# An expert layer's routing by tanh on ScalarE, two of seven GpSimd sums on VectorE, and another step order

## Chip, cores and metric

The kernel runs on the 8 cores of one Trainium2 chip. Each core takes 4 of the 32 sequences, and the cores exchange nothing. The metric is the device time of the slowest core in microseconds; lower is better.

## What is computed

Two transformer blocks, one behind the other, on x of 32 x 256 x 128 in fp32:

```python
x = _layernorm(x + attention_A(x))                 # 16 heads of 8, rotary, all keys, bias
y = x + attention_B(layernorm(x, ln1_w))  # 16 heads of 8, causal
y = y + moe_mlp(layernorm(y, ln2_w))
x = _layernorm(x + y)

def moe_mlp(x, router_w, w1, w2):                  # E = 8 experts, K = 2, F = 256
    probs = softmax(x @ router_w)
    rw, sel = top_k(probs, K)
    rw = rw / rw.sum(axis=-1, keepdims=True)
    h = gelu(einsum('nc,ecf->enf', x, w1e), approximate=False)
    y_all = einsum('enf,efc->nec', h, w2e)         # all experts, for every token
    return (take(y_all, sel) * rw).sum(axis=1)
```

Here attention_A and attention_B stand for the two attentions. The weight of a chosen expert is exp(logit) over the sum of the two chosen exponentials. For two experts with a difference d = second logit - best logit this is a logistic function: 0.5 - 0.5 tanh(d / 2) for the best and 0.5 + 0.5 tanh(d / 2) for the second.

## The kernel before

A core's 4 sequences are units 0 to 3; a unit is 256 tokens, two tiles of 128. For each unit the work is cut into steps of three stages: A (first attention), B (second attention), M (expert layer), and W for weights and constants. A string, ORDER (lines 41 to 74), lists all steps, written out by hand. Each of the five engines walks this same list in its own block and does its part of each step, in that order; semaphores keep the data right. So a step's place sets its place on every engine that has a part in it, and on the SP queue, which issues the DMAs of the steps "pack", "mt", "load" and "end". The function places (line 100) walks the list as well and gives each step its PSUM banks, the least recently used ones; TensorE waits until the bank's last reader is done.

In stages A and B a unit has 8 chunks of scores. Step "max" makes scores on TensorE and their row maxima on VectorE (lines 812 and 815); "mt" turns the maxima and sends them by DMA into the rows of a second product; "exp" makes the scores again and the exponentials on ScalarE (line 523); in stage B GpSimd then masks them (line 436); "pv" is the product with the values. "Ut", "ot", "proj" finish the attention, with the norm's statistics on VectorE (stats_of, line 730) and the power -1/2 on GpSimd (line 447); "z" normalises (line 743) and "in" transposes the result for the next stage and splits it into a high and a low fp16 part (lines 503 and 785).

Stage M, for unit u:

- "logits": the router product on TensorE, a copy to SBUF on ScalarE (line 530).
- "rank": VectorE finds the best logit, every logit's fall below it (line 850), and every expert's rank from all pairs (lines 849 to 853). GpSimd then raises e to the fall (line 460, a pow of 16 elements).
- "route": VectorE keeps the two best, sums them, takes the reciprocal and multiplies (lines 857 to 861): the gate.
- "up 0" to "up 3", four chunks of 512 of the 2048 hidden features: three fp16 products on TensorE, two gelus on ScalarE (line 540 in fp32 into hid_f, line 541 in fp16 into hid), and the low part, hid_f minus hid, on GpSimd (line 426, chunks 0 and 2 of units 0 to 2) or on VectorE (line 867, the others). There are two hid_f buffers: ScalarE waits for the low part of the chunk before the last one.
- "down 0" and "down 1", one for each tile: products on TensorE for all 8 experts; VectorE multiplies by the gate into tmp (line 752, 8 x 128 elements), GpSimd adds the 8 experts by three halvings (line 467) and adds the residual (line 468). There are two tmp buffers. The very last tile is summed on VectorE, in two halves ("down 3 1" and "rest", lines 881 to 889).
- "out": statistics of the sum; "end": the last norm and the output DMA.

"W busy" are six products on constants with no reader, which keep TensorE at work.

Of the kernel before, what the change touches and what calls it, by code (L numbers as in the profile page):

```python
# [46 lines left out]
A exp 0 5 | A pv 0 0 | A pack 2 | A max 1 3 | A exp 0 6 | A max 1 4 | A pv 0 1 | A max 1 5 | A exp 0 7 | A max 1 6
W vals 1 | A mt 1 0 | A pv 0 2 | A max 1 7 | A pv 0 3 | W vals 2 | A split 1 | A max 2 0 | A exp 1 0 | A exp 1 1
A mt 1 1 | A pack 3 | A ut 0 | A split 2 | A exp 1 2 | A max 2 1 | A ot 0 | A max 2 2 | W vals 3 | A xpb 0 | A xpb 1
A v 3 | A split 3 | A max 2 3 | A exp 1 3 | A proj 0 | A pv 1 0 | A exp 1 4 | A exp 1 5 | W load 4 | A max 2 4  # L50
A pv 1 1 | A mt 2 0 | A max 2 5 | A exp 1 6 | A exp 1 7 | A max 2 6 | A z 0 | A max 2 7 | A pv 1 2 | A exp 2 0
A max 3 0 | B in 0 | A pv 1 3 | A max 3 1 | A exp 2 1 | W load 5 | A mt 2 1 | A exp 2 2 | B pack 0 | A ut 1
A exp 2 3 | A max 3 2 | A max 3 3 | A ot 1 | B qk 0 | A proj 1 | A exp 2 4 | A pv 2 0 | A mt 3 0 | A exp 2 5
A max 3 4 | A exp 2 6 | W load 6 | A pv 2 1 | A max 3 5 | A max 3 6 | W load 7 | A exp 2 7 | A pv 2 2 | A max 3 7
A pv 2 3 | A exp 3 0 | A z 1 | B max 0 0 | A mt 3 1 | A exp 3 1 | A ut 2 | B max 0 1 | B in 1 | A ot 2 | A exp 3 2
B max 0 2 | B max 0 3 | B qk 1 | A exp 3 3 | A exp 3 4 | A xpb 2 | A xpb 3 | A pv 3 0 | B max 0 4 | A exp 3 5
A proj 2 | A exp 3 6 | A pv 3 1 | B max 0 5 | A exp 3 7 | B max 0 6 | B pack 1 | A pv 3 2 | A z 2 | A pv 3 3
B mt 0 0 | W load 8 | B max 0 7 | B max 1 0 | A ut 3 | W split 3 | W busy 7 | B mt 0 1 | B exp 0 0 | A ot 3 | B in 2
B v 0 | B exp 0 1 | A proj 3 | B exp 0 2 | B exp 0 3 | B max 1 1 | B qk 2 | B exp 0 4 | B pv 0 0 | B max 1 2
B exp 0 5 | B max 1 3 | B v 1 | A z 3 | B pv 0 1 | B max 1 4 | B in 3 | B exp 0 6 | B max 1 5 | B exp 0 7 | W load 9  # L60
B max 1 6 | B pack 2 | B max 1 7 | B v 2 | B qk 3 | B mt 1 0 | B max 2 0 | B max 2 1 | B pv 0 2 | W split 4
B max 2 2 | B pack 3 | B pv 0 3 | B mt 1 1 | B exp 1 0 | B max 2 3 | B ut 0 | B exp 1 1 | B v 3 | B max 2 4
B exp 1 2 | B mt 2 0 | B max 2 5 | B ot 0 | B exp 1 3 | B max 2 6 | B exp 1 4 | B max 2 7 | B exp 1 5 | B proj 0
B pv 1 0 | B exp 1 6 | B exp 1 7 | B max 3 0 | B pv 1 1 | B mt 2 1 | B exp 2 0 | B max 3 1 | B z 0 | B exp 2 1
B pv 1 2 | B max 3 2 | B exp 2 2 | B max 3 3 | B pv 1 3 | B exp 2 3 | B max 3 4 | B exp 2 4 | B max 3 5 | B ut 1
# [902 lines left out]
```

## Time and profile before

| | |
|---|---|
| median of 3 runs | 197.0 us (195.86 to 197.55) |
| profiled execution, own time | 197.73 us |
| its span, slowest core | 196.0 us (cores 192.5 to 196.0) |
| TensorE matmul busy | 160.5 us (82%) |
| VectorE busy | 164.3 us (84%) |
| ScalarE busy | 116.2 us (59%) |
| GpSimd busy | 121.5 us (62%) |
| mean granted TensorE clock, slowest core | 0.936 |

The span runs from the first to the last instruction of the core; the own time has what lies around it as well. In the views PE is TensorE, DVE is VectorE, ACT is ScalarE, POOL is GpSimd, and L460 is line 460 of the kernel. A busy share is a mean over stages with different limits, so the rows below are taken by stage where they can be.

### The profile page before, as it was taken

How to read it: one execution, taken by the hardware profiler on the slowest of the kernel's cores; microseconds unless marked ns; L12 is line 12 of the kernel's file. 1: busy time of each engine (PE TensorE's matmuls, PEld its weight loads, DVE VectorE, ACT ScalarE, POOL GpSimd, SP SyncE). 2: the span in 40 equal slices, each digit the busy share in tenths (PEclk: the TensorE clock that was granted, in tenths of full speed). 3: DMA queues.
4: the chain of work that ended last, by engine and by line, in shares of the span. 5: the costliest groups of instructions: out<-in, count | busy, mean ns of one | idle time of the engine just before them, and what ended most of it. 6: DMA issues, size and time to landing. Idle time of an engine off the chain costs nothing.

```text
span 196.0 us, 4991 instructions; the slowest of 8 cores (192.5 to 196.0 us)
## 1 busy us (share of the span) xinstructions
PE 160.5 (82%) x2009; PEld 103.9 (53%) x2009; DVE 164.3 (84%) x297; ACT 116.2 (59%) x182; POOL 121.5 (62%) x149
## 2 busy tenths in 40 slices
...
DVE  7495989999999987999998976879994674899594
...
DMA packets 12089, 7.67 MB, mean 39 GB/s; under 512 B 1953, under 2 KB 11938, under 8 KB 12066
## 3 DMA queue, kind: packets, MB, share of 16 engines
q1 hardware_dynamic: 11778, 7.02, 12.7%
...
q14 instruction: 7, 0.06, 0.1%
...
## 4 chain that ended last, share of the span: by engine, by line
DVE 37%; PE 27%; POOL 16%; issue 7%; ACT 7%; DMA 4%; POOLq 0%; ACTq 0%; DVEq 0%
DVE mx L812 9%; PE psum L666 8%; DVE mx L815 7%; POOL tmp L467 5%; PE psum L622 4%; POOL hid L426 4%; PE psum L650 4%; DMA pt<-in_w_a 3%; DVE hid L867 3%; DVE z L743 3%; ACT pt L523 3%; PE psum L548 3%; PE psum L626 3%; POOL odds L460 2%; PE psum L553 2%
## 5 line engine op out<-in xcount | busy, mean ns | idle before, releaser
L523 ACT ACTIVATE pt<-psum 128x1024 f32<-128x1024 f32 (+1 forms) x64 | 56.4, 914 | 9.0 <-PE psum L650 8.3
L812 DVE TENSOR_REDUCE mx<-psum 128x4 bf16<-128x1024 f32 x32 | 37.3, 1217 | 1.0 <-PE psum L622 1.0
L815 DVE TENSOR_REDUCE mx<-psum 128x6 bf16<-128x768 f32 x32 | 29.5, 952 | 4.4 <-PE psum L626 4.3
L666 PE MATMUL psum<-pt,v 128*32 128x256 f32 (+1 forms) x512 | 30.4, 358 | 0.8 <-ACT pt L523 0.8
L447 POOL TENSOR_TENSOR rstd<-ve,halfc 128x2 f32<-128x2 f32 (+1 forms) x11 | 10.0, 907 | 31.1 <-DVE ve L835 29.5
L436 POOL TENSOR_SCALAR_AFFINE_SELECT pt<-pt 128x512 f32<-128x512 f32 x32 | 21.0, 672 | 11.1 <-ACT pt L523 10.5
L548 PE MATMUL psum<-xs,w1s 128*128 128x256 f16 x192 | 24.4, 285 | 2.2 <-ACT hid L541 2.2
L548 PE MATMUL psum<-w2s,hid 128*128 128x128 f16 x384 | 22.3, 219 | 3.6 <-DVE hid L867 3.6
L622 PE MATMUL psum<-qk 31*128 31x256 f16 (+1 forms) x256 | 23.1, 267 | 1.3 <-ACT pt L523 0.7
L548 PEld LDWEIGHTS psum<-w2s,hid 128*128 128x128 f16 x384 | 21.6, 98 | 4.3 <-issue 3.4
L540 ACT ACTIVATE hid_f<-psum 128x1024 f32<-128x1024 f32 x16 | 16.4, 1028 | 12.2 <-POOL hid L426 9.2
L467 POOL TENSOR_TENSOR tmp<-tmp 128x512 f32<-128x512 f32 (+2 forms) x21 | 20.9, 994 | 4.2 <-DVE tmp L752 2.8
L650 PE MATMUL psum<-qk 32*128 32x256 f16 (+1 forms) x256 | 20.5, 259 | 2.4 <-DVE xs L785 1.0
L548 PEld LDWEIGHTS psum<-xs,w1s 128*128 128x128 f16 x192 | 19.1, 102 | 5.4 <-ACT hid L541 2.4
L666 PEld LDWEIGHTS psum<-pt,v 128*32 128x32 f32 x512 | 13.8, 109 | 11.6 <-issue 4.0
L867 DVE TENSOR_TENSOR hid<-hid_f,hid 128x1024 f16<-128x1024 f32 x10 | 13.6, 1370 | 6.5 <-ACT hid L541 6.5
L541 ACT ACTIVATE hid<-psum 128x1024 f16<-128x1024 f32 x16 | 16.4, 1026 | 0.0
L426 POOL TENSOR_TENSOR hid<-hid_f,hid 128x1024 f16<-128x1024 f32 x6 | 13.9, 2308 | 2.7 <-ACT hid L541 2.6
L410 POOL TENSOR_TENSOR qs<-rot 128x256 f16<-128x256 f32 x7 | 5.3, 751 | 14.8 <-DVE rot L794 14.8
L622 PEld LDWEIGHTS psum<-qk 31*128 31x128 f16 x256 | 7.7, 93 | 11.9 <-issue 3.8
L650 PEld LDWEIGHTS psum<-qk 32*128 32x128 f16 x256 | 6.8, 92 | 12.7 <-issue 4.5
L460 POOL TENSOR_TENSOR odds<-ec,fall 128x16 f32<-128x16 f32 x4 | 12.7, 3175 | 1.2 <-DVE fall L850 1.1
...
## 6 DMA issues: line engine op xcount, KB each, us to landing
...
qk<-mt SPq DMA_DIRECT2D x16, 4.0 KB
...
```

Source lines behind the costliest of these rows:

```text
L426: pool.tensor_tensor(hid[u % 2][:, 1, chunk, :], hid_f[c % 2][:, :, :], hid[u % 2][:, 0, chunk, :], ALU.subtract).then_inc(pool_low, 1)
L436: pool.affine_select(out=blocks, in_=blocks, pattern=[[0, 2], [0, 2], [1, P]], compare_op=ALU.is_ge, fill=0.0, base=0, channel_multiplier= ...
L460: pool.tensor_tensor(odds[u][:, :, :], ec[:, :, :], fall[u][:, :, :], ALU.pow).then_inc(odds_done, 1)
L467: link(pool.tensor_tensor(t[:, 0:half, :], t[:, 0:half, :], t[:, half:2 * half, :], ALU.add))
L523: act.activation(pt[pt_at[at] % PT_SLOTS][:, :, 0:n], src, ACT.Exp, scale=SCALE).then_inc(a_free, 1)
L548: last = pe.matmul(dst, wide(a), moving(b), start=start and n == 0, stop=stop and n == 2)
L622: last = pe.matmul(ps[:, to:to + keys], qk[u][g:g + DATA, q, 0, qt * P:(qt + 1) * P], qk[u][g:g + DATA, q, 1, 0:keys], start=s == "A" or q ...
L650: last = pe.matmul(ps[:, to:to + T - start], qk[u][g:g + GROUP, q, 1, kt * P:(kt + 1) * P], qk[u][g:g + GROUP, q, 0, start:T], start=True, ...
L666: last = pe.matmul(ps[32 * j:32 * j + 32, start:T], v[u][:, kt, 2 * (J * (q // 2) + j) + q % 2, :], probs, start=kt == 0 and q % 2 == 0, s ...
L812: dve.tensor_reduce(mx[u][:, 1:3, heads], ps[:, :].rearrange("p (h t n) -> p t h n", t=TILES, h=2), AX.X, ALU.max).then_inc(d_free, 1)
L815: dve.tensor_reduce(mx[u][:, :, heads], blocks, AX.X, ALU.max).then_inc(d_free, 1)
L867: dve.tensor_tensor(hid[u % 2][:, 1, chunk, :], hid_f[c % 2][:, :, :], hid[u % 2][:, 0, chunk, :], ALU.subtract).then_inc(vector_low, 1)
```

## The change

- Routing. GpSimd's pow is gone, with its constant. VectorE's rank now also picks the second expert's fall (a multiply of rank = 1 with the fall, and a reduction, into drop), and turns the rank into -0.5 or +0.5 (and more), scaled. A new step, "lean", is a tanh of drop / 2 on ScalarE. The route on VectorE is two tensor_scalars, one for each tile, and a multiply that keeps the two best.
- Sums. Of the seven tile sums of GpSimd, those of (unit 2, tile 1) and (unit 3, tile 0) are made on VectorE: one reduction over the experts, read with a stride, and an add.
- Order. The whole list is written anew, with the four "lean" steps in it. In stage M, "proj 2" now stands behind "up 0 0", "in 2" behind "up 1 0", "in 3" ahead of "down 0 1", "down 2 0" ahead of "up 3 3", and "W busy 7" has moved there from stage B. In stage A, packs, loads, v and masks change places.

The diff, with the list cut to its beginning and its stage M:

```diff
--- before.py
+++ after.py
@@ -20,7 +20,7 @@
 CHUNKS = QUADS * 2
 BANK = 512
 NF = E * F // P
-CONSTS = 2 + 2
+CONSTS = 2 + 1
 HALF = H // 2
 UPS = 4
 MSCALE = 64.0
@@ -39,38 +39,39 @@
...
-W split 0 | W busy 0 | A pack 0 | A in 0 | W load 0 | W busy 1 | W split 1 | A qk 0 0 | W busy 2 | A in 1 | A qk 0 1
-A qk 1 0 | A qk 1 1 | W bias 0 | W split 2 | A in 2 | A v 0 | A in 3 | W load 1 | A max 0 0 | A max 0 1 | A max 0 2
-A split 0 | W busy 3 | A max 0 3 | A qk 2 0 | A pack 1 | A qk 2 1 | W busy 4 | A mt 0 0 | A max 0 4 | W busy 5
...
-B mt 3 0 | M in 0 | B exp 2 5 | B pv 2 0 | B max 3 6 | B exp 2 6 | B exp 2 7 | B pv 2 1 | B max 3 7 | M rank 0
-B exp 3 0 | M logits 0 | B exp 3 1 | B pv 2 2 | B mt 3 1 | B pv 2 3 | B ot 1 | B exp 3 2 | B exp 3 3 | B ut 2
-B proj 1 | B ot 2 | M route 0 | B z 1 | B exp 3 4 | B exp 3 5 | B pv 3 0 | B exp 3 6 | B exp 3 7 | B proj 2
-M up 0 0 | M in 1 | B pv 3 1 | B pv 3 2 | B z 2 | M up 0 1 | B pv 3 3 | M logits 1 | M up 0 2 | B ut 3 | M rank 1
-M in 2 | M up 0 3 | B ot 3 | M up 1 0 | B proj 3 | M up 1 1 | M rank 2 | M logits 2 | B z 3 | M up 1 2 | M down 0 0
-M down 0 1 | M in 3 | M up 1 3 | M up 2 0 | M rank 3 | M route 1 | M up 2 1 | M logits 3 | M up 2 2 | M down 1 0
-M up 2 3 | M down 1 1 | M up 3 0 | M route 2 | M up 3 1 | M up 3 2 | M route 3 | M up 3 3 | M down 2 0 | M down 2 1
-M out 0 | M out 1 | M down 3 0 | M down 3 1 | M end 0 | M out 2 | M end 1 | M rest 3 | M end 2 | M out 3 | M end 3
+A split 0 | W split 0 | W busy 0 | A pack 0 | A in 0 | W split 1 | W busy 1 | W vals 0 | W vals 1 | W load 0
+A qk 0 0 | W vals 2 | A in 1 | A qk 0 1 | A qk 1 0 | A v 0 | A split 1 | W load 1 | W busy 2 | W split 2 | A in 2
+W load 2 | A in 3 | A qk 1 1 | W bias 0 | A v 1 | A max 0 0 | A max 0 1 | A pack 1 | A split 2 | A max 0 2
...
+A max 2 7 | A exp 2 0 | A z 0 | A v 3 | A pv 1 3 | A max 3 0 | A xpb 3 | A pack 3 | A exp 2 1 | A ut 1 | A mt 2 1
...
+M logits 0 | B ot 1 | B exp 3 0 | B mt 3 1 | B exp 3 1 | B pv 2 2 | B pv 2 3 | B exp 3 2 | M rank 0 | M lean 0
+B proj 1 | B exp 3 3 | B ut 2 | B z 1 | M route 0 | B exp 3 4 | B exp 3 5 | B pv 3 0 | B exp 3 6 | B ot 2
+B exp 3 7 | M up 0 0 | B proj 2 | M in 1 | M up 0 1 | B z 2 | B pv 3 1 | B pv 3 2 | B pv 3 3 | M logits 1 | M up 0 2
+B ut 3 | M rank 1 | M up 0 3 | B ot 3 | M up 1 0 | M lean 1 | M in 2 | B proj 3 | M rank 2 | B z 3 | M up 1 1
+M logits 2 | M up 1 2 | M down 0 0 | M in 3 | M lean 2 | M up 1 3 | M down 0 1 | M rank 3 | M up 2 0 | M logits 3
+M route 1 | M up 2 1 | M up 2 2 | M route 2 | M down 1 0 | M up 2 3 | M down 1 1 | M up 3 0 | W busy 7 | M up 3 1
+M up 3 2 | M down 2 0 | M up 3 3 | M route 3 | M down 2 1 | M down 3 0 | M out 0 | M down 3 1 | M out 1 | M lean 3
+M end 0 | M out 2 | M end 1 | M rest 3 | M end 2 | M out 3 | M end 3
@@ -150,6 +151,8 @@
 
     vector_lows = {x for x in steps if x[1] == "up" and (x[2] == UNITS - 1 or x[3] % 2 == 1)}
 
+    vector_sums = {(UNITS - 2, 1), (UNITS - 1, 0)}
+
     x_v = x.rearrange("(n t p) c -> n p t c", t=TILES, p=P)
     out_v = out.rearrange("(n t p) c -> n p t c", t=TILES, p=P)
 
@@ -187,7 +190,6 @@
         big = sb("big", [P, P], f16)
         ropes = sb("ropes", [P, 2, T])
         masks = sb("masks", [P, P], f16)
-        ec = sb("ec", [P, TILES, E])
         ties = sb("ties", [P, E, E])
 
 
@@ -231,9 +233,10 @@
         rank = each("rank", [P, TILES, E])
         best = sb("best", [P, TILES])
         fall = each("fall", [P, TILES, E])
-        odds = each("odds", [P, TILES, E])
-        total = sb("total", [P, TILES])
-        wts = sb("wts", [P, TILES])
+        second = sb("second", [P, TILES, E])
+        drop = each("drop", [P, TILES])
+        lean = each("lean", [P, TILES])
+        share = each("share", [P, TILES, E])
         gate = each("gate", [P, TILES, E])
 
         psum = ctx.enter_context(nc.psum_tensor("psum", [P, BANKS * BANK], f32))
@@ -263,8 +266,8 @@
         stats_done = {s: sem(f"stats_done_{s}") for s in "ABM"}
         rstd_done = {s: sem(f"rstd_done_{s}") for s in "ABM"}
         z_done = {s: sem(f"z_done_{s}") for s in "AB"}
-        ranked, odds_done, gate_done = sem("ranked"), sem("odds_done"), sem("gate_done")
-        summed = sem("summed")
+        ranked, lean_done, gate_done = sem("ranked"), sem("lean_done"), sem("gate_done")
+        pool_summed = sem("pool_summed")
         out_done = sem("out_done")
 
         stats_last, rstd_last, out_last = sem("stats_last"), sem("rstd_last"), sem("out_last")
@@ -314,6 +317,10 @@
             mine = step in vector_lows
             ups = [x for x in steps if x[:2] == step[:2] and (x in vector_lows) == mine]
             return vector_low if mine else pool_low, ups.index(step) + 1
+
+        def pool_sums(k):
+
+            return sum(divmod(n, TILES) not in vector_sums for n in range(k))
 
         def max_chunk(c):
 
@@ -383,7 +390,6 @@
                     link(last)
             last.then_inc(ident_made, 1)
             pool.memset(halfc[:, :, :], -0.5).then_inc(consts, 1)
-            pool.memset(ec[:, :, :], float(np.e)).then_inc(consts, 1)
             pool.wait_ge(ident_made, 1)
 
             for s, step, *args in steps:
@@ -455,18 +461,15 @@
                     pool.wait_ge(x1_done, u + 1)
                     pool.tensor_tensor(x12[u][:, :, :], x2[u][:, :, :], x1[u][:, :, :], ALU.add).then_inc(x12_done, 1)
                     pool.wait_ge(x12_done, u + 1)
-                if step == "rank":
-                    pool.wait_ge(ranked, u + 1)
-                    pool.tensor_tensor(odds[u][:, :, :], ec[:, :, :], fall[u][:, :, :], ALU.pow).then_inc(odds_done, 1)
-                if step == "down" and at != LAST_TILE:
+                if step == "down" and at != LAST_TILE and (u, args[1]) not in vector_sums:
                     i = args[1]
                     n = TILES * u + i
                     pool.wait_ge(d_free, d_done("M", "down", u, i))
                     t = tmp[n % 2]
                     for half in (4, 2, 1):
                         link(pool.tensor_tensor(t[:, 0:half, :], t[:, 0:half, :], t[:, half:2 * half, :], ALU.add))
-                    pool.tensor_tensor(acc[u][:, i, :], t[:, 0, :], x12[u][:, i, :], ALU.add).then_inc(summed, 1)
-                    pool.wait_ge(summed, n + 1)
+                    pool.tensor_tensor(acc[u][:, i, :], t[:, 0, :], x12[u][:, i, :], ALU.add).then_inc(pool_summed, 1)
+                    pool.wait_ge(pool_summed, pool_sums(n + 1))
 
         @block.scalar
         def _(act):
@@ -528,6 +531,9 @@
                     act.activation(ut[s][:, args[1] // 2, :], ps[:, 0:T], ACT.Copy).then_inc(a_free, 1)
                 if step == "logits":
                     act.activation(lg[u][:, :, :], ps[:, 0:TILES * E].rearrange("p (t e) -> p t e", e=E), ACT.Copy).then_inc(a_free, 1)
+                if step == "lean":
+                    act.wait_ge(ranked, u + 1)
+                    act.activation(lean[u][:, :], drop[u][:, :], ACT.Tanh, scale=0.5).then_inc(lean_done, 1)
                 if step == "ot":
                     act.activation(ot[u][:, :], ps[:, 0:T], ACT.Copy).then_inc(a_free, 1)
                 if step == "up":
@@ -847,18 +853,21 @@
                     others = lg[u][:, :, :].unsqueeze(2).to_broadcast([P, TILES, E, E])
                     dve.tensor_reduce(best[:, :], lg[u][:, :, :], AX.X, ALU.max)
                     link(dve.tensor_tensor(ahead[:, :, :].rearrange("p (t e) o -> p t e o", e=E), others, mine, ALU.subtract))
-                    dve.tensor_tensor(fall[u][:, :, :], lg[u][:, :, :], wide(best[:, :]), ALU.subtract).then_inc(ranked, 1)
+                    dve.tensor_tensor(fall[u][:, :, :], lg[u][:, :, :], wide(best[:, :]), ALU.subtract)
                     link(dve.tensor_tensor(ahead[:, :, :].rearrange("p (t e) o -> p t e o", e=E), ahead[:, :, :].rearrange("p (t e) o -> p t e o", e=E),
                                            ties[:, :, :].unsqueeze(1).to_broadcast([P, TILES, E, E]), ALU.is_ge))
                     link(dve.tensor_reduce(rank[u][:, :, :].rearrange("p t e -> p (t e)"), ahead[:, :, :], AX.X, ALU.add))
+                    link(dve.scalar_tensor_tensor(second[:, :, :], rank[u][:, :, :], 1.0, fall[u][:, :, :], ALU.is_equal, ALU.mult))
+                    dve.tensor_reduce(drop[u][:, :], second[:, :, :], AX.X, ALU.add).then_inc(ranked, 1)
+
+                    link(dve.tensor_scalar(rank[u][:, :, :], rank[u][:, :, :], -0.5, 1.0 / W2_SCALE, ALU.add, ALU.mult))
                 if step == "route":
 
-                    dve.wait_ge(odds_done, u + 1)
-                    link(dve.scalar_tensor_tensor(odds[u][:, :, :], rank[u][:, :, :], 1.5, odds[u][:, :, :], ALU.is_lt, ALU.mult))
-                    link(dve.tensor_reduce(total[:, :], odds[u][:, :, :], AX.X, ALU.add))
-                    link(dve.tensor_scalar(total[:, :], total[:, :], W2_SCALE, None, ALU.mult))
-                    link(dve.reciprocal(wts[:, :], total[:, :]))
-                    dve.tensor_tensor(gate[u][:, :, :], odds[u][:, :, :], wide(wts[:, :]), ALU.mult).then_inc(gate_done, 1)
+                    dve.wait_ge(lean_done, u + 1)
+                    for i in range(TILES):
+                        last = dve.tensor_scalar(share[u][:, i, :], rank[u][:, i, :], lean[u][:, i:i + 1], 0.5 / W2_SCALE, ALU.mult, ALU.add)
+                    link(last)
+                    dve.scalar_tensor_tensor(gate[u][:, :, :], rank[u][:, :, :], 1.0 / W2_SCALE, share[u][:, :, :], ALU.is_lt, ALU.mult).then_inc(gate_done, 1)
                 if step == "up" and at in vector_lows:
 
                     c = args[1]
@@ -869,11 +878,17 @@
                     i = args[1]
                     k = TILES * u + i
                     dve.wait_ge(gate_done, u + 1)
-                    if k >= 2:
-
-                        dve.wait_ge(summed, k - 1)
+                    if k >= 2 and divmod(k - 2, TILES) not in vector_sums:
+
+                        dve.wait_ge(pool_summed, pool_sums(k - 1))
                     es = slice(0, E // 2) if at == LAST_TILE else slice(0, E)
                     gated(tmp[k % 2], ps, i, es, u).then_inc(d_free, 1)
+                    if (u, i) in vector_sums:
+
+                        dve.wait_ge(x12_done, u + 1)
+                        dve.wait_ge(d_free, d_done(*at))
+                        link(dve.tensor_reduce(half_sum[:, :], tmp[k % 2][:, :, :].rearrange("p e c -> p c e"), AX.X, ALU.add))
+                        link(dve.tensor_tensor(acc[u][:, i, :], half_sum[:, :], x12[u][:, i, :], ALU.add))
                     if at == LAST_TILE:
 
                         dve.wait_ge(x12_done, u + 1)
@@ -890,10 +905,11 @@
                     stats_of(acc, u, [i]).then_inc(stats_last, 1)
                 if step == "out":
                     if u < UNITS - 1:
-                        dve.wait_ge(summed, TILES * (u + 1))
+                        if pool_sums(TILES * (u + 1)):
+                            dve.wait_ge(pool_summed, pool_sums(TILES * (u + 1)))
                         stats_of(acc, u).then_inc(stats_done["M"], 1)
                     else:
-                        dve.wait_ge(summed, TILES * (u + 1) - 1)
+                        dve.wait_ge(pool_summed, pool_sums(TILES * (u + 1) - 1))
                         stats_of(acc, u, range(TILES - 1)).then_inc(stats_last, 1)
                 if step == "end":
                     if u < UNITS - 1:
```

## Rows read from the trace of the kernel before

**Rows 1.** The page's slices: VectorE's busy tenths in 40 slices of 4.9 us.
```profile
DVE  7495989999999987999998976879994674899594
```

**Rows 2.** Stretches of the slowest core: bounds and length, engines' busy us, PEclk, DMA.
```profile
139.90:158.20 18.30, 17.96 (x262) 16.84 (x259) 13.70 (x23) 8.96 (x12) 17.49 (x14) 1.00 0.01 2
158.20:160.36 2.16, 0.00 (x1) 0.01 (x1) 2.16 (x3) 2.00 (x3) 2.16 (x2) 1.00 0.00 0
160.36:167.46 7.10, 7.08 (x48) 5.40 (x49) 2.59 (x4) 3.77 (x5) 6.97 (x4) 0.76 0.01 2
173.00:176.27 3.27, 0.00 (x1) 0.04 (x2) 3.13 (x8) 1.07 (x2) 1.47 (x2) 1.00 0.00 0
176.27:181.80 5.53, 5.52 (x96) 5.34 (x96) 5.29 (x13) 0.00 (x0) 4.09 (x5) 1.00 0.01 4
118.00:196.00 78.00, 55.37 (x748) 47.66 (x736) 59.38 (x123) 40.31 (x55) 63.48 (x57) 0.91 0.03 8
```

**Rows 3.** Groups of GpSimd from 117 us: shapes, count, busy us, mean ns, idle before.
```profile
L467 POOL TENSOR_TENSOR tmp<-tmp 128x512 f32<-128x512 f32 (+2 forms) x21 | 20.9, 994 | 4.2 <-DVE tmp L752 2.8
L426 POOL TENSOR_TENSOR hid<-hid_f,hid 128x1024 f16<-128x1024 f32 x6 | 13.9, 2308 | 2.7 <-ACT hid L541 2.6
L460 POOL TENSOR_TENSOR odds<-ec,fall 128x16 f32<-128x16 f32 x4 | 12.7, 3175 | 1.2 <-DVE fall L850 1.1
...
L468 POOL TENSOR_TENSOR ya<-tmp,xin 128x128 f32<-128x128 f32 x7 | 3.2, 455 | 0.6
```

**Rows 4.** Groups of VectorE from 117 us, by form.
```profile
L867 DVE TENSOR_TENSOR hid<-hid_f,hid 128x1024 f16<-128x1024 f32 x10 | 13.6, 1370 | 6.5 <-ACT hid L541 6.5
L752 DVE TENSOR_TENSOR tmp<-psum,gate 128x1024 f32<-128x1024 f32 x7 | 8.4, 1218 | 0.3 <-PE psum L548 0.2
...
L850 DVE TENSOR_TENSOR fall<-lg,best 128x16 f32<-128x16 f32 x4 | 3.2, 788 | 0.1
...
L889 DVE TENSOR_REDUCE ya<-tmp 128x128 f32<-128x640 f32 x1 | 1.2, 1232 | 0.0
...
L851 DVE TENSOR_TENSOR ahead<-ahead,ties 128x128 f32<-128x128 f32 x4 | 1.1, 281 | 0.0
...
L881 DVE TENSOR_REDUCE half_sum<-tmp 128x128 f32<-128x512 f32 x1 | 1.0, 1025 | 0.1
```

**Rows 5.** Groups of ScalarE from 117 us, by form.
```profile
L540 ACT ACTIVATE hid_f<-psum 128x1024 f32<-128x1024 f32 x16 | 16.4, 1028 | 12.2 <-POOL hid L426 9.2 <-DVE hid L867 1.4 <-PE psum L548 1.4
...
L540 ACT ACT_TABLE_LOAD x1 | 1.3, 1283 | 0.0
...
L530 ACT ACTIVATE lg<-psum 128x16 f32<-128x16 f32 x4 | 0.8, 193 | 0.0
```

**Rows 6.** GpSimd in order of time: start us, length us, instruction, what ended idle time.
```profile
118.79 2.92 POOL L460 TENSOR_TENSOR odds<-ec,fall 128x16 f32<-128x16 f32 x1 [1.08 <-DVE fall L850]
121.67 2.42 POOL L436 TENSOR_SCALAR_AFFINE_SELECT pt<-pt 128x512 f32<-128x512 f32 x4
```

**Rows 7.** TensorE in order of time: proj 2 and the first up chunk.
```profile
124.11 0.71 PE L685 MATMUL psum<-proj_bs,ot 128*128 128x128 f32 x4
124.66 1.47 PE L548 MATMUL psum<-xs,w1s 128*128 128x256 f16 x12
```

**Rows 8.** The chain that ended last, in order of time: start us, length us, what.
```profile
134.12 2.15 DVE fall L850
...
138.76 0.50 DVE stats L733 x2
...
173.71 0.35 DVE odds L857
...
174.90 0.11 DVE hid L867
...
183.90 0.70 DVE tmp L752
...
193.66 0.35 DVE z L743
```

More of the change, by code:

```diff
@@ L47 @@
[L47 to L65, printed above, removed]
-B mt 3 0 | M in 0 | B exp 2 5 | B pv 2 0 | B max 3 6 | B exp 2 6 | B exp 2 7 | B pv 2 1 | B max 3 7 | M rank 0
@@ new lines @@
+W busy 3 | A max 0 3 | A split 3 | A qk 2 0 | A qk 2 1 | A mt 0 0 | W busy 4 | A xpb 0 | W load 3 | A max 0 4
+W busy 5 | A max 0 5 | A exp 0 0 | A max 0 6 | A max 0 7 | A v 2 | W busy 6 | A xpb 1 | A exp 0 1 | A max 1 0
+A mt 0 1 | A exp 0 2 | A max 1 1 | A qk 3 0 | A xpb 2 | W load 4 | A exp 0 3 | A pack 2 | A max 1 2 | A qk 3 1
+W load 5 | W vals 3 | A exp 0 4 | A exp 0 5 | A pv 0 0 | A exp 0 6 | A max 1 3 | A max 1 4 | A pv 0 1 | A mt 1 0
+A max 1 5 | A max 1 6 | A exp 0 7 | A pv 0 2 | A max 1 7 | A pv 0 3 | A max 2 0 | A exp 1 0 | A exp 1 1 | A ut 0
@@ new lines @@
+W load 6 | A mt 1 1 | A max 2 1 | A exp 1 2 | A max 2 2 | A ot 0 | A max 2 3 | A exp 1 3 | A proj 0 | A exp 1 4
+A pv 1 0 | A mt 2 0 | A exp 1 5 | A max 2 4 | A exp 1 6 | A pv 1 1 | A max 2 5 | A exp 1 7 | A max 2 6 | A pv 1 2
+A max 2 7 | A exp 2 0 | A z 0 | A v 3 | A pv 1 3 | A max 3 0 | A xpb 3 | A pack 3 | A exp 2 1 | A ut 1 | A mt 2 1
+A exp 2 2 | A max 3 1 | A ot 1 | A max 3 2 | W load 7 | B in 0 | A exp 2 3 | A max 3 3 | A pv 2 0 | A exp 2 4
+A max 3 4 | B qk 0 | A exp 2 5 | A mt 3 0 | A proj 1 | A exp 2 6 | A pv 2 1 | A exp 2 7 | A max 3 5 | B pack 0
@@ new lines @@
+A max 3 6 | A pv 2 2 | A max 3 7 | A exp 3 0 | A z 1 | A pv 2 3 | A exp 3 1 | A ut 2 | A mt 3 1 | A exp 3 2
+B max 0 0 | B pack 1 | B in 1 | A exp 3 3 | A ot 2 | B max 0 1 | B max 0 2 | B qk 1 | A exp 3 4 | B max 0 3
+A proj 2 | A pv 3 0 | A exp 3 5 | A pv 3 1 | B mt 0 0 | B max 0 4 | A exp 3 6 | A z 2 | A exp 3 7 | A pv 3 2
+B max 0 5 | B max 0 6 | B in 2 | B exp 0 0 | A pv 3 3 | B max 0 7 | A ut 3 | B max 1 0 | W split 3 | W load 8
+A ot 3 | B exp 0 1 | B mt 0 1 | B v 0 | B exp 0 2 | B exp 0 3 | B max 1 1 | A proj 3 | B v 1 | B exp 0 4 | B max 1 2
@@ new lines @@
+B qk 2 | B pv 0 0 | B exp 0 5 | B max 1 3 | B pv 0 1 | B exp 0 6 | A z 3 | B exp 0 7 | W load 9 | B max 1 4
+B pack 2 | B v 2 | B max 1 5 | B in 3 | B max 1 6 | B mt 1 0 | B max 1 7 | B v 3 | B qk 3 | B pack 3 | B max 2 0
+W split 4 | B pv 0 2 | B max 2 1 | B max 2 2 | B pv 0 3 | B mt 1 1 | B max 2 3 | B exp 1 0 | B ut 0 | B exp 1 1
+B exp 1 2 | B max 2 4 | B exp 1 3 | B max 2 5 | B exp 1 4 | B max 2 6 | B ot 0 | B max 2 7 | B mt 2 0 | B proj 0
+B exp 1 5 | B pv 1 0 | B exp 1 6 | B exp 1 7 | B max 3 0 | B pv 1 1 | B mt 2 1 | B max 3 1 | B exp 2 0 | B max 3 2
```

4 lines of the change are left out of this document (2 added, 2 removed).

## Prediction

> **What bounds the kernel now.** I read the page's slices first. VectorE runs at nine tenths or more in most slices up to about 118 us and in few behind that [rows 1]. Up to there the per-head maxima hold it, and the change leaves their number alone. So the stage to read is 118 to 196 us, the expert layer: VectorE is busy 59.38 of 78 us, GpSimd 63.48, TensorE 55.37.
>
> The stretches of that stage come next [rows 2]. From 139.9 to 158.2 us TensorE is full (17.96 of 18.30 us). Then it stands for 2.16 us, does unit 3's four up chunks in 7.10 us at a mean granted clock of 0.76 (part of it on the lower of the two levels, 1.2 GHz), stands again for 3.27 us before 176.27, works 5.53 us and is done at 181.8. GpSimd is full from 139.9 to 167.5 but for 0.9 us. That is what the first stand hangs on: ScalarE waits for a hid_f buffer whose low part GpSimd has yet to make, and pows and sums are in front of it in GpSimd's order. Behind 181.8 there are 14.2 us of VectorE, GpSimd and the output alone.
>
> Then the groups, for prices: GpSimd's in [rows 3], VectorE's in [rows 4], ScalarE's in [rows 5].
>
> **What the change takes from GpSimd.** Four pows at 3175 ns are 12.7 us. A tile's sum is three halvings at 994 ns and an add at 455 ns, 3.44 us, and two of them go: 6.9 us. Together 19.6 us of the stage's 63.48. With 43.9 us left in it, GpSimd is no longer full, and the question is what is late next.
>
> **What it adds to VectorE.** Two strided reductions of 8 x 128 = 1024 elements. No row has that size, but two have the form: 512 elements 1025 ns, 640 elements 1232 ns [rows 4]. The line through both is 1.62 ns per element, so 1025 + 512 x 1.62 = 1.85 us. Bounds: 1.22 us, what the gated multiply of 1024 elements costs (L752), and 2 x 1025 = 2.05. I take 1.85: same operation, same stride. The add behind it is 0.28 us (128 elements from SBUF, L851), and with the waits between, a moved sum is 2.25 us. Both come late in VectorE's list, where nothing covers them.
> Routing: the rank gets three small instructions. The old route is five chained ones in 174.90 - 173.71 = 1.2 us [rows 8], so 0.24 each: +0.7 us. The new route has three, two of them not chained, 0.5 us in place of 1.2. Net nothing over a unit, but the share before the tanh is longer.
>
> **What it adds to ScalarE.** Four tanh of two elements, each at most the 193 ns of the copy of 16 [rows 5]: 0.8 us in all. The first stands among the exponentials, the next two between gelus, the last behind all gelus, beside a VectorE low part that takes longer. The upper bound, a table load each, is a rival below.
> The Trainium skill, ScalarE: Activation LUTs, section Table sets: the hidden batching unit, lists tanh with exp, sets gelu apart, and advises to do all calls of one set before the next; that speaks against a tanh between gelus. The trace has a single load of 1283 ns in this stage and no tanh, so no run here shows yet which set serves it.
>
> **The steps, by TensorE's clock.**
> 1. *To the first up chunk.* Unit 0's pow holds GpSimd for 2.92 us from 118.79, and the four masks come behind it, from 121.67 [rows 6]. Products pv 3 0 wait for two of these masks, and exp 3 6, exp 3 7, proj 2 and up 0 0 stand behind pv 3 0. Without the pow the masks follow the exponentials. Late next are the row maxima's DMA and ot 2, now in front of exp 3 7. I put up 0 0 at 123.5 in place of 124.66 [rows 7]: -1.2 us, an estimate between 0 (ot 2 as late as before) and about -2 (the masks' 2.92 less what ScalarE had to do anyway).
> 2. *To the first down tile, 139.9.* From up 0 0 it was 15.2 us. Proj 2 moves behind up 0 0, +0.7 [rows 7]. In 2 moves behind up 1 0, so its cast waits on ScalarE for two gelus and a tanh; that may cost TensorE again what it stood before, and I add 0.2. First down tile: 123.5 + 15.2 + 0.9 = 139.6.
> 3. *To the end of down 1 1.* The same four down tiles and five up chunks in another order, 18.3 us [rows 2]: 157.9. A third and fourth pow lay in GpSimd's work up to the end of the stand at 160.36; without them, 6.3 us, the low part that ended it comes well before 157.9.
> 4. *Unit 3's up chunks.* So TensorE no longer stands 2.16 us and stays on the higher clock. A down tile is 5.53 / 2 = 2.76 us. An up chunk is at most (18.3 - 4 x 2.76) / 5 = 1.45 us; a transposition and a router product lie in that remainder too, so I take 1.35. Down 2 0 now stands before up 3 3, and six filler products, half a chunk's twelve, are moved in: 4 x 1.35 + 2.76 + 0.7 = 8.9. Up 3 3 ends at 166.8.
> 5. *To VectorE's last part.* Two gelus of 1.03, the low part 1.37 [rows 4], route 3 0.5: 170.7. TensorE does down 2 1 meanwhile, where it stood 3.27 us before. Queued behind route 3 is all that VectorE still has to do.
> 6. *VectorE's ending.* Two gated tiles with sums, 2 x (1.22 + 2.25) = 6.9, and unit 0's statistics, 0.9 (0.50 for the two first instructions [rows 8]): 178.5. From the last tile's first half at 183.90 to the end of the last normalisation, 193.66 + 0.35, it was 10.1 us; unit 1's statistics now lie inside, +0.9, and GpSimd's sums no longer stretch the small instructions there, -0.7 (bounds 0 and -1.2): 10.3, so 188.8. Then the 2.0 us to the span's end as before: 190.8.
> 7. *VectorE and GpSimd in each other's way.* The subtraction L850 took 2.15 us at 134.12 [rows 8] against a mean of 0.79 [rows 4], while GpSimd made a low part. The rank has three more such small instructions. Most such waits fall beside TensorE's chain; I add 1.0 us, bounds 0 and 4. Span 191.8.
> The Trainium skill, SBUF — State Buffer, section Who interferes with whom, says that a VectorE instruction with two SBUF inputs and a GpSimd one that reads SBUF block each other for a whole instruction, and that tensor_reduce never contends on trn2. The L850 row agrees. By the second half the reductions of step 6 would cost the same beside GpSimd's sums, by a plain reading of L850 up to 2 us more each.
> 8. *Before 118 us.* The order there is rewritten too: A qk 1 1, A v 0, A v 3, packs 1 and 3, weight loads and masks move past one another on SP, GpSimd and ScalarE. VectorE's work is the same and it is the full engine: 0. Pack 3 now stands behind mt 2 0 on SP and may be late for max 3 0. Bounds -1.5 and +2, as VectorE's idle share in the slices of [rows 1] allows.
>
> Sum: 196.0 - 191.8 = 4.2 us off the profiled execution, whose own time is 197.73: 193.5 us. It lies 0.7 above the median of 197.0, so against the median 192.8, rounded to 193.0.
>
> **The rivals.**
> *The end takes it back.* The small instructions stay stretched (+0.7), the reductions cost their upper bound (+0.4), and the new order loses 2 us before 118: 193.0 + 3.1 = 196.1, no change. For it: VectorE works alone for the last 18 us. Against it: GpSimd has little to do there.
> *Table loads.* If tanh isn't in gelu's table, the second and third tanh cost two loads of 1283 ns each and the last one: 6.4 us on ScalarE, of which 4 to 6 in the chain, as in 2 and up 1 3 wait for it: 197 to 199, no change. For it: no row excludes it. Against it: copies run both before and after the one load without another.
> *VectorE held by GpSimd, the slower side.* Ranks 1 to 3 and routes 1 and 2 each wait once for a low part or a sum in progress, 2.0 us as L850 did, all in the chain: 10 us, less the 1.0 counted and some 2 us by which the buffer is early in step 3: 200. It makes the kernel slower from four such waits. Against it: GpSimd has 19.6 us less in which to hold anything.
> *More than forecast.* No such waits (-1.0), 1.5 us won before 118 and 0.5 in step 1: 190.0.
>
> **How the numbers follow.** About 1% (2 us) is what a measurement of this kernel tells from no change: under 195.0 is faster, over 199.0 slower. Forecast (191 to 195) 0.60, more than forecast 0.08: faster 0.68. The end takes it back 0.16, tables 0.06: same 0.22. Held by GpSimd, 0.10: slower. The range leaves that one out with the table loads and ends between them and 196.1: 190.0 to 197.5. The forecast's own is 191 to 195.
>
> **What would show it.** Right: GpSimd's busy time near 102 us; TensorE without a stand of over 1 us between the first down tile and up 3 3, and the full granted clock there; up 0 0 near 123.5; strided reductions of 1.8 to 1.9 us. Wrong: further table loads among the gelus; VectorE's rank rows with means over 1 us; a first down tile later than 141; the last maximum of stage B later than 119.

## The result: 200.9 us, and the profile after

| | before | after |
|---|---|---|
| median | 197.0 us (195.6 to 199.8, 16 runs) | 200.9 us (197.8 to 203.5, 16 runs) |
| ratio, 95% interval | | 1.0077 [1.0042, 1.0112] |
| profiled execution: own time, span | 197.73, 196.0 us | 197.92, 196.2 us |
| spans of the eight cores | 192.5 to 196.0 us | 193.2 to 196.2 us |

Ratios, here and below, are made from the runs that lie within 1.5% of the same kernel's fastest and in which no die ran at a lower clock (5 of the 16 of the changed kernel), while medians hold every run. No gain, then, but a loss, 0.8% by the ratio and 2% by the medians; the forecast was 193.0.

The page of the changed kernel (slowest core, core 0): its busy line, then three of its lines of slices (40 slices of 4.9 us).
```profile
PE 162.1 (83%) x2009; PEld 104.2 (53%) x2009; DVE 164.0 (84%) x305; ACT 117.2 (60%) x186; POOL 105.3 (54%) x136
...
PE   8878788989999899889979999994799999976000
...
DVE  7788999994999797999995796938696697779994
...
PEclk9996999966999999999985999999999999999755
```
GpSimd is down from 121.5 us to 105.3, as meant. TensorE's granted clock dips at 39 to 49 and at 98 to 108 us, and VectorE's busy share falls to 4 tenths at 44 to 49 and to 5 at 103 to 108 us, where [rows 1] has 9 and 8.

The stage from 118 us in stretches, as in [rows 2]: bounds, length, busy us of PE, PEld, DVE, ACT, POOL, granted clock, DMA.
```profile
143.96:170.50 26.54, 26.39 (x364) 24.84 (x362) 20.95 (x36) 17.68 (x21) 22.45 (x18) 1.00 0.01 2
170.50:176.09 5.59, 4.59 (x82) 4.44 (x81) 4.13 (x5) 2.03 (x3) 5.20 (x6) 1.00 0.01 3
...
118.00:196.00 78.00, 56.20 (x784) 48.53 (x784) 60.14 (x132) 42.51 (x62) 48.56 (x47) 0.92 0.03 8
```
Of the two stands of [rows 2] (stretches in which TensorE waits idle) the first is gone and the second is down to 1.00 us (ahead of 174.35), and the low clock between them is gone: from the first down tile (143.96) to the end of up 3 3 (170.50) TensorE is busy for 26.39 of 26.54 us at the full clock. But that stretch begins 4.1 us later than before (139.9).

TensorE in order of time ahead of it: start, length, instruction, idle time and what ended it.
```profile
133.25 1.47 PE L554 MATMUL psum<-xs,w1s 128*128 128x256 f16 x12
137.77 0.41 PE L559 MATMUL psum<-idf,o 128*128 128x128 f32 x2 [3.04 <-DVE o L830]
...
142.50 0.29 PE L554 MATMUL psum<-rts,xs 128*128 128x8 f16 x6 [1.04 <-DVE xs L791]
```
The chain of waits, same stretch: what led to that 3.04 us.
```profile
128.96 1.03 ACT hid L547
129.99 0.07 issue
130.06 2.13 POOL hid L432
132.19 1.73 POOL rstd L453
133.92 0.03 issue
133.95 2.95 DVE z L749 x2
136.90 0.28 DVE rec L829
137.17 0.02 issue
137.20 0.43 DVE o L830
```
VectorE in order of time, the last up chunk's low part and route 3.
```profile
172.68 1.52 DVE L876 TENSOR_TENSOR hid<-hid_f,hid 128x1024 f16<-128x1024 f32 x1 [1.43 <-ACT hid L547]
174.13 1.36 DVE L868 TENSOR_SCALAR share<-rank,lean 128x8 f32<-128x8 f32 x2
175.53 0.64 DVE L870 SCALAR_TENSOR_TENSOR gate<-rank,share 128x16 f32<-128x16 f32 x1
176.09 1.21 DVE L758 TENSOR_TENSOR tmp<-psum,gate 128x1024 f32<-128x1024 f32 x1
177.41 1.97 DVE L890 TENSOR_REDUCE half_sum<-tmp 128x128 f32<-128x1024 f32 x1
179.40 0.29 DVE L891 TENSOR_TENSOR ya<-half_sum,xin 128x128 f32<-128x128 f32 x1
```

### The profile page after: what moved, and what is told of

The parts are those of the page before. It is cut to its first block, busy times and chain, and to the rows that moved or that the text cites. A ratio compares the mean times of both kernels' runs of the same rounds, so it can differ in the third digit from the quotient of the medians.

```text
span 196.2 us, 4992 instructions; the slowest of 8 cores (193.2 to 196.2 us)
## 1 busy us (share of the span) xinstructions
PE 162.1 (83%) x2009; PEld 104.2 (53%) x2009; DVE 164.0 (84%) x305; ACT 117.2 (60%) x186; POOL 105.3 (54%) x136
## 4 chain that ended last, share of the span: by engine, by line
PE 37%; DVE 36%; ACT 9%; POOL 7%; issue 6%; DMA 3%; ACTq 1%; POOLq 0%; DVEq 0%
DVE mx L818 12%; PE psum L554 10%; PE psum L672 9%; DVE mx L821 5%; PE psum L656 5%; PE psum L628 4%; PE psum L632 4%; ACT hid_f L546 3%; DMA pt<-in_w_a 3%; DVE tmp L758 3%; DVE z L749 2%; DVE rot L800 2%; ACT hid L547 2%; POOL hid L432 2%; PE psum L691 2%
## 5 line engine op out<-in xcount | busy, mean ns | idle before, releaser
L526 ACT ACTIVATE pt<-psum 128x1024 f32<-128x1024 f32 (+1 forms) x64 | 57.1, 914 | 16.0 <-PE psum L656 15.5
L672 PE MATMUL psum<-pt,v 128*32 128x256 f32 (+1 forms) x512 | 32.5, 378 | 0.0
L628 PE MATMUL psum<-qk 31*128 31x256 f16 (+1 forms) x256 | 22.5, 268 | 3.5 <-DVE bias L773 1.0
L656 PE MATMUL psum<-qk 32*128 32x256 f16 (+1 forms) x256 | 22.4, 272 | 2.6 <-DVE o L830 1.2
L554 PE MATMUL psum<-xs,w1s 128*128 128x256 f16 x192 | 23.4, 273 | 0.1
L554 PEld LDWEIGHTS psum<-xs,w1s 128*128 128x128 f16 x192 | 18.2, 98 | 2.5 <-DVE tmp L758 0.4
L876 DVE TENSOR_TENSOR hid<-hid_f,hid 128x1024 f16<-128x1024 f32 x10 | 13.0, 1298 | 6.3 <-ACT hid L547 6.2
L470 POOL TENSOR_TENSOR tmp<-tmp 128x512 f32<-128x512 f32 (+2 forms) x15 | 17.0, 1133 | 1.0
L632 PE MATMUL psum<-masks,big 128*128 128x256 f16 x64 | 13.0, 286 | 0.0
```

The costliest lines, as they stand in the source:

```text
L526: act.activation(pt[pt_at[at] % PT_SLOTS][:, :, 0:n], src, ACT.Exp, scale=SCALE).then_inc(a_free, 1)
L554: last = pe.matmul(dst, wide(a), moving(b), start=start and n == 0, stop=stop and n == 2)
L628: last = pe.matmul(ps[:, to:to + keys], qk[u][g:g + DATA, q, 0, qt * P:(qt + 1) * P], qk[u][g:g + DATA, q, 1, 0:keys], start=s == "A" or q ...
L632: last = pe.matmul(ps[:, i * BANK + P:i * BANK + 3 * P], big[:, :], masks[:, :].unsqueeze(1).to_broadcast([P, 2, P]), start=False, stop=True)
L656: last = pe.matmul(ps[:, to:to + T - start], qk[u][g:g + GROUP, q, 1, kt * P:(kt + 1) * P], qk[u][g:g + GROUP, q, 0, start:T], start=True, ...
L672: last = pe.matmul(ps[32 * j:32 * j + 32, start:T], v[u][:, kt, 2 * (J * (q // 2) + j) + q % 2, :], probs, start=kt == 0 and q % 2 == 0, s ...
```

## The experiments

Twelve kernels, each timed beside the kernel before, whose median was 196.3 to 197.2 us in these comparisons. A ratio is that to the kernel before, with its 95% interval.

**The parts apart.** Is it the order that costs, or the arithmetic that brings nothing? The old list with four lean steps put in is set against the new list with the old routing.
```diff
 # route_only: old list, tanh; all seven sums stay on GpSimd
-B proj 1 | B ot 2 | M route 0 | ... | M up 1 0 | B proj 3
+B proj 1 | B ot 2 | M lean 0 | M route 0 | ... | M up 1 0 | M lean 1 | B proj 3
-vector_sums = {(UNITS - 2, 1), (UNITS - 1, 0)}
+vector_sums = set()
 # both_old_order: the same list, vector_sums as changed
 # sums_only: old list, pow routing, vector_sums as changed
 # order_only: new list without lean, pow routing, vector_sums = set()
```


> The step order and the sums of the kernel before, with the routing by tanh alone: the four tanh steps are put into the old list behind ot 2, up 1 0, in 3 and up 2 3. Theory 1 (the new order costs what the arithmetic gains: lower TensorE clock in stage B, and a serial chain from proj 2 over z 2 to ut 3): 192 to 195 us, 2 to 5 us under the kernel before, as 12.7 us of pows leave GpSimd where it is full. Theory 2 (the arithmetic itself gains nothing, since the small VectorE steps and the tanh take it back): 196 to 199 us.

> The old step order with both arithmetic changes: tanh routing and two sums on VectorE. Theory 1: the fastest of these four, 191 to 194 us, 3 to 6 us under the kernel before. Theory 2: 196 to 200 us, like the changed kernel.

> The old order and the old routing by pow, with the two sums (unit 2 tile 1, unit 3 tile 0) on VectorE. Theory 1: 194 to 197 us, at most 3 us gained, as VectorE's ending gets 4.5 us longer while the wait of 2 us for GpSimd's sum goes. Theory 2: 197 to 200 us.

> The new step order alone, without the tanh steps, with the old routing by pow on GpSimd and all seven sums on GpSimd. Theory 1: slower than the kernel before by 3 to 8 us, 200 to 205 us. Theory 2: within 2 us of the kernel before, 195 to 199 us.

| kernel | median | ratio to before |
|---|---|---|
| route_only | 191.97 us | 0.9766 [0.9697, 0.9836] |
| both_old_order | 192.73 us | 0.9801 [0.9744, 0.9859] |
| sums_only | 198.55 us | 1.0126 [1.0046, 1.0206] |
| order_only | 203.69 us | 1.036 [1.0308, 1.0412] |

The arithmetic gains 2% on the old list, and the tanh alone gives as much; both_old_order isn't told apart from route_only, though it was expected to be the fastest of the four. The sums alone cost 1.3%, as the second theory had it for them. The new order costs 3.6% with the old arithmetic. In route_only GpSimd's pow of [rows 6] no longer stands ahead of the masks. TensorE's two longest waits of 118 to 178 us there, by what ended them (us, times, longest):
```profile
PE psum L559 <- DVE z L749: 1.2, 1, 1.2
PE psum L554 <- DVE hid L876: 1.2, 1, 1.2
```
No stand is longer, where before had 2.16 and 3.27 us [rows 2]; up 0 0 starts at 123.30, and from 154 to 168 us all eight cores have the full clock, where six had a mean of 0.88 before.

**Which half of the list.** The lists are crossed behind the last maximum of unit 2 to 3's first chunk in stage B ("B max 3 0", about 105 us).
```diff
 # oldAB_newM: old list to "B max 3 0", new list behind it
 # newAB_oldM: new list to "B max 3 0", old list with lean behind it
```


> Both arithmetic changes; the list is that of before up to the first maximum chunk of stage B's unit 3 (max 3 0), and the new one from there on. The filler W busy 7 stays in stage B, so stage M has none. Theory P (the new order loses in stage M: proj 2 stands behind up 0 0, so GpSimd's rstd and VectorE's z 2 and ut 3 come late and TensorE stands about 3 us): 196 to 199 us. Theory C (it loses before, in stages A and B, where TensorE falls to the lower clock): 192 to 194 us.

> The counterpart: both arithmetic changes, the new list up to the same max 3 0, and behind it the old list with the tanh steps; the filler stands behind up 3 0. Theory P: 192 to 194 us, as with the whole old list. Theory C: 196 to 199 us.

198.22 us, and 197.17 us (0.9942 [0.9895, 0.999]). OldAB_newM has no ratio; its fastest run, 197.15 us, is 3.3 us above the slowest of the whole old list with both parts (193.84). NewAB_oldM's ratio is 0.0141 above that list's 0.9801, some 2.8 us, and the two intervals don't meet. So both halves of the new list cost time, and neither theory holds alone.

**One repair each.**
```diff
 # proj2_first
-M up 0 0 | B proj 2 | M in 1 | M up 0 1 | B z 2
+B proj 2 | M up 0 0 | M in 1 | B z 2 | M up 0 1
 # fill_b
-B max 2 4 | B exp 1 3
+B max 2 4 | W busy 7 | B exp 1 3
```


> The changed kernel with two steps moved back: proj 2 in front of up 0 0, and z 2 in front of up 0 1. Theory P: 194 to 196 us, TensorE's stand ahead of ot 3 gone (3.0 us in the changed kernel) and z 2 not stretched by GpSimd. Theory C: 197 to 199 us, the 3 us are lost again further on.

> The changed kernel with six more filler products in stage B, behind max 2 4, where TensorE stood for 1.24 us before it fell to the lower clock (the filler of stage M stays and is now number 8). Theory C: 195 to 197 us, with a granted clock of over 0.9 from 101 to 110 us (0.62 on the slowest core of the changed kernel). Theory P: 197 to 199 us, the clock better or not, since the stand in stage M is there again.

Proj2_first: 197.63 us, 1.0001 [0.996, 1.0042], where its first theory had 194 to 196 us; no stand of over 1.3 us is left before the down tiles, and z 2 comes 4.2 us behind the start of up 0 0 (132.32 on its slowest core) instead of 8.6. Fill_b: 200.86 us, 1.0171 [1.0093, 1.0248]: no gain at all, and longer than either theory had it. Yet its edit did to the clock what it was made for. The changed kernel's core 1 in 4 us stretches:
```profile
96.00:100.00 4.00, 2.76 (x32) 1.47 (x26) 3.64 (x6) 2.99 (x4) 3.50 (x6) 0.84 0.00 0
100.00:104.00 4.00, 4.00 (x30) 1.85 (x32) 3.15 (x8) 1.54 (x3) 0.57 (x1) 0.50 0.01 3
104.00:108.00 4.00, 4.00 (x62) 1.92 (x56) 1.84 (x4) 2.61 (x6) 2.61 (x4) 0.81 0.01 4
```
The same stretches of fill_b's core 1:
```profile
96.00:100.00 4.00, 3.86 (x48) 2.15 (x44) 3.93 (x7) 3.18 (x6) 4.00 (x4) 1.00 0.28 88
100.00:104.00 4.00, 3.39 (x38) 1.88 (x42) 3.91 (x6) 2.35 (x5) 2.24 (x4) 1.00 0.02 4
104.00:108.00 4.00, 4.00 (x71) 1.89 (x60) 3.26 (x9) 3.35 (x6) 2.62 (x5) 1.00 0.01 3
```
In the changed kernel all eight cores fall to 1.2 GHz here (mean clock 0.84 to 0.92 over 98 to 119 us); in fill_b none does (1.00 on all). But the stand before ot 3 is still there, and six of fill_b's cores are low at 133 to 147 us (0.84 to 0.88), where four of the changed kernel's were. In proj2_first it is the other way round: no core is low at 133 to 147 us, and all eight are at 98 to 119 us (0.76 to 0.84). Each repair takes the low clock from its own place alone; these are readings of one execution each.

**Both repairs.**
```diff
 # fill_proj2: the two edits above together
 # oldAB_newM_p2: oldAB_newM with proj2_first's edit
 # fill_ab_proj2: fill_proj2, and "A max 2 1 | W busy 7" in stage A
```


> The changed kernel with both single repairs together: six filler products behind the last maximum of unit 2's fifth chunk in stage B (so that no core's TensorE falls at 98 to 119 us), and proj 2 and z 2 of stage B ahead of up 0 0 and up 0 1 (so that no stand of 3 us comes before ot 3). Both losses seen so far are about 3 to 5 us on each core. If the two account for the new order's cost (theory of two places), cores without another fall of the clock end at about 187 to 190 us of span and the median is 190 to 194 us (ratio 0.965 to 0.985, like both parts on the old order, 192.7). If the new order costs elsewhere too, or a repair in one place only moves the low clock to another, the median stays at 195 to 199 us.

> The old step list up to the last maximum of unit 2 to 3 in stage B, the new list behind it (as in the run that gave 198.2 us), but with proj 2 ahead of up 0 0 and z 2 ahead of up 0 1. Theory of the proj 2 chain: the stand before ot 3 and the lower clock at 133 to 147 us, which six of eight cores showed in the run without this move, go, and the median falls by 4 to 6 us to 192 to 194 us, that of both new parts on the old list. If the rest of the new stage M costs as well (the step of the third and fourth route, or the filler left out of it), it stays at 195.5 us or above.

> As the run with both repairs, and six more filler products in stage A behind max 2 1, where the changed kernel's core 0 fell to 0.56 of the clock at 40 to 48 us. If the single cores that fall in stage A set the slowest core's time, the slowest spans come down to those of the other cores and the median falls by 1 to 4 us below the run without this filler. If the falls in stage A are not a matter of how busy TensorE was there, it is the same within 1 us, or longer by the filler's own 1 us.

| kernel | median | ratio to before |
|---|---|---|
| fill_proj2 | 194.45 us | 0.983 [0.9758, 0.9903] |
| oldAB_newM_p2 | 192.38 us | 0.9761 [0.9724, 0.9799] |
| fill_ab_proj2 | 193.64 us | 0.9751 [0.9676, 0.9826] |

Two small edits of the list turn 1.0077 into 0.983. Both new parts on the old list gave 0.9801, so the two places are 0.0247 of 0.0276, nine tenths of what the order costs, and the intervals allow all of it. In fill_proj2 all cores have the full clock in both places. In oldAB_newM_p2 the low clock at 133 to 147 us is gone on all cores (1.00, where six of oldAB_newM's had 0.74 to 0.91). Whether the filler in stage A adds to fill_proj2's gain can't be told: the intervals with and without it overlap.

**The moved sums on the repaired list.**
```diff
 # oldAB_newM_p2_gp
-vector_sums = {(UNITS - 2, 1), (UNITS - 1, 0)}
+vector_sums = set()
```


> As the run with the old list to stage B, the new one behind it and proj 2 ahead of up 0 0 (192.4 us, with both new parts), but with all seven tile sums on GpSimd. If the moved sums are worth nothing on either list, as the pair on the old list says (192.0 without, 192.7 with), this gives 191.5 to 193 us. If they pay on the new stage M, whose step order was made with them, it is 194 us or more; if they cost VectorE 2 x 2.2 us at the end, as the forecast has it, 188 to 191 us.

189.91 us, 0.9675 [0.964, 0.9711]: the best of all, and its interval lies below that of the same kernel with the sums moved. So the sums on VectorE cost 0.0086 x 196 = 1.7 us here, as the last case of the expectation has it. VectorE's ending with the moved sums (lines count one lower in these two kernels): start, length, instruction.
```profile
170.47 1.21 DVE L757 TENSOR_TENSOR tmp<-psum,gate 128x1024 f32<-128x1024 f32 x1
171.79 1.96 DVE L889 TENSOR_REDUCE half_sum<-tmp 128x128 f32<-128x1024 f32 x1
...
174.31 1.22 DVE L757 TENSOR_TENSOR tmp<-psum,gate 128x1024 f32<-128x1024 f32 x1 [0.24 <-PE psum L553]
175.64 1.90 DVE L889 TENSOR_REDUCE half_sum<-tmp 128x128 f32<-128x1024 f32 x1
...
188.23 0.35 DVE L748 TENSOR_SCALAR z<-ya,mv,rstd 128x128 f32<-128x128 f32 x1 [0.45 <-POOL rstd L447]
```
And with all sums on GpSimd:
```profile
169.09 1.23 DVE L757 TENSOR_TENSOR tmp<-psum,gate 128x1024 f32<-128x1024 f32 x1
172.31 1.23 DVE L757 TENSOR_TENSOR tmp<-psum,gate 128x1024 f32<-128x1024 f32 x1 [2.00 <-POOL ya L470]
...
175.52 0.69 DVE L757 TENSOR_TENSOR tmp<-psum,gate 128x512 f32<-128x512 f32 x1 [1.10 <-POOL ya L470]
...
185.83 0.35 DVE L748 TENSOR_SCALAR z<-ya,mv,rstd 128x128 f32<-128x128 f32 x1 [0.45 <-POOL rstd L447]
```
Though VectorE now waits for GpSimd's sums (2.00 and 1.10 us), the ending from the first gated tile takes 186.18 - 169.09 = 17.1 us instead of 188.58 - 170.47 = 18.1. That is 1.0 of the 1.7 us. The rest lies ahead of it: the first gated tile starts 1.4 us earlier, and this kernel's cores keep the full clock from 154 to 168 us where the other's had 0.90 to 0.93. Why the sums would do that was not tried.

## Why the prediction was wrong

**The arithmetic (the costs of the new operations, rivals of the tables): right.** Strided reductions 1.97 and 1.91 us against 1.85; the add behind 0.29 against 0.28; four tanh of 0.195 to 0.206 us against 0.19; one table load of 1283 ns in the whole stage, at the first gelu, so ScalarE changes between gelu and tanh without one. That is against the plain reading of the Trainium skill, ScalarE: Activation LUTs, section Table sets: the hidden batching unit, which does not list tanh with gelu; the measurement decides. On the old list, where steps 2 and 8 do not arise, both parts gave 192.7 us. That this is the 192.8 that the sum came to is in part luck: the sum also holds terms of the new list (0.9 in step 2, 0.7 for the filler in step 4).

**Step 8 (the order before 118 us costs 0): wrong, the first cause.** "VectorE's work is the same and it is the full engine: 0" overlooked that VectorE has to be fed. On the slowest core its last maximum of stage B ended at 118.7 us against 117.9, though it had been 3.3 us ahead at 39 us; it waited 9.0 us for TensorE's scores between 15 and 118 us, before 5.3. Some 2.6 us of that lead went between 39 and 52 us, where core 0, alone of the eight, is at 0.56 to 0.59 of the clock for 8 us; what sets that off was not separated. The other fall is on every core: TensorE stands 1.2 us at 96 to 100 us and then falls to 1.2 GHz. TensorE of core 0 around it:
```profile
98.81 0.39 PE L632 MATMUL psum<-masks,big 128*128 128x256 f16 x2
100.44 0.34 PE L656 MATMUL psum<-qk 32*128 32x256 f16 x4 [1.24 <-DVE o L830]
...
103.64 1.22 PE L691 MATMUL psum<-proj_bs,ot 128*128 128x128 f32 x4
104.80 0.50 PE L656 MATMUL psum<-qk 32*128 32x256 f16 x4
105.23 1.51 PE L672 MATMUL psum<-pt,v 128*32 128x256 f32 x16
```
The products of exp 1 3 wait for ut 0's bank. VectorE frees it by L830, and in front of that stands its join of the maxima (L826), and beside that on GpSimd the weights' low parts of "W split 4":
```profile
98.36 1.31 DVE L826 TENSOR_TENSOR mx<-mx 128x8 bf16<-128x8 bf16 x1
99.59 0.34 DVE L829 RECIPROCAL rec<-psum 128x32 f32<-128x32 f32 x1
...
95.42 4.22 POOL L426 TENSOR_TENSOR w2s<-tmp,w2s 128x1024 f16<-128x1024 f32 x2 [1.17 <-ACT w2s L502]
```
The join's median is 0.18 us; here it ends when GpSimd's second instruction does, at 99.6. The Trainium skill, SBUF — State Buffer, section Who interferes with whom, says that a VectorE instruction with two SBUF inputs contends with a GpSimd one that reads SBUF, and the row agrees. But the kernel before has this join too, just as long (1.31 us); TensorE stands 0.70 us there and keeps the full clock. What differs is what TensorE has to do meanwhile. In the old list "B v 3" stood between exp 1 1 and exp 1 2 and gave it products for this time, and only mt 2 0, behind exp 1 2, took ut 0's bank; the new list has v 3 thirteen steps ahead of exp 1 1, a move that step 8 does not name. TensorE at this place, core 1 of the kernel before, then core 1 of fill_b:
```profile
99.27 0.28 PE L638 MATMUL psum<-idb,mx 128*8 128x128 bf16 x2 [0.70 <-DVE o L824]
...
98.64 0.83 PE L581 MATMUL psum<-const-bfloat16-1.0 128*128 128x256 bf16 x6
...
100.91 0.34 PE L656 MATMUL psum<-qk 32*128 32x256 f16 x4 [0.61 <-DVE mx L821]
```
Fill_b's edit brings the longest wait from 1.24 to 0.61 us, and the low clock is gone. It does two things at once: it gives TensorE six products, and as the filler takes a bank in the function places, exp 1 3 gets the bank of exp 1 1 and waits for ut 0 no more. So the runs show that this stand and the low clock behind it go together; which of the two did it, and whether v 3 alone would, was not tried.

**Step 2 (proj 2 behind up 0 0: +0.7, another +0.2): wrong, the second cause.** The +0.7 counted the moved products on TensorE and not what queues behind them. With proj 2 later, its statistics end at 128.8 us; GpSimd takes up 0 0's low part first (2.13), then rstd 2 (1.76 against a median of 0.73), and z 2 comes behind up 0 1's low part on VectorE, where its two instructions take 2.95 us beside GpSimd's work; two of L749 take 0.60 us in the ending. Ut 3 stands behind z 2 and ot 3 behind ut 3: 3.04 us. The 1.04 us are the term of +0.2, too small: in 2's cast came behind two gelus and a tanh, as step 2 said. The first down tile came at 143.96 against 139.6. From up 0 0 to it the changed kernel takes 18.6 to 19.9 us on its eight cores, where the forecast had 16.1 and before 15.2 (16.1 on one core). Proj2_first and oldAB_newM_p2 show the chain: with proj 2 and z 2 back, the stand of 3.04 us goes, and proj2_first takes 15.5 us on all eight cores; the wait for in 2's cast stays, 1.16 us.

**Step 1 (up 0 0 at 123.5): only half right.** In the changed kernel up 0 0 came at 125.4 on core 0; 0.8 us of the difference had been lost by the last maximum of stage B. Behind the stand at 100 us TensorE is busy there for 24.72 of 24.92 us, at a mean clock of 0.86, so up 0 0 waits for TensorE's own earlier work. On cores 1 and 3, which end at 196.1 and 196.0 us, up 0 0 comes at 122.7, so what they lose lies behind it. On the old list it came at 123.30.

**Steps 3 and 4: right.** From the first down tile to the end of up 3 3 26.5 us against 27.2, at the full clock.

**Step 5 (3.9 us): 5.6.** Low part 1.52 and route 3 2.0 us instead of 0.5, beside GpSimd's last sums. This is the mechanism of the rival "VectorE held by GpSimd", as is z 2's 2.95 us in step 2; but of the ranks and routes that the rival names, route 1 alone was held for as long (2.30 us for its two shares, from 156.54), and TensorE did not wait for it.

**Step 6 (18.1 us to the end of VectorE's work): right to 0.1**, 176.1 to 194.2, by luck in part: the two tiles and unit 0's statistics took 8.3 us instead of 7.8, the rest 9.8 instead of 10.3. What it did not ask is whether the sums should be there: left on GpSimd, on the repaired list, the ending is 1.0 us shorter.

The total on core 0: 191.8 forecast, +4.4 at the first down tile (step 8 and 1: +1.9 at up 0 0, step 2: +2.5), -0.7 in steps 3 and 4, +1.7 in step 5, less 1.0 allowed in step 7: 196.2, the span. Of the prediction's signs of being wrong, one came: a first down tile later than 141.
